# The last group's routing ahead of the first expert unit, the counts and weights behind the first wave

**Trace summary.** The page is one execution under the profiler, slowest core; times in us unless marked ns, Lnnn a source line. Parts: engine busy times, 40 slices in busy tenths (PEclk is TensorE's granted clock), DMA queues, the critical chain, the costliest instruction groups (busy, mean ns, idle before and its releaser), DMA issues.

```text
span 237.6 us, 3172 instructions
## 1 busy us (share of the span) xinstructions
PE 162.0 (68%) x1022; PEld 135.4 (57%) x1022; DVE 158.8 (67%) x412; ACT 88.4 (37%) x147; POOL 83.3 (35%) x87
## 2 busy tenths in 40 slices
PE   3996410079769400499999998987899999994000
PEld 2542310079659300268788886865698999994000
DVE  5838889747898815579997867367537755566332
ACT  2775297513834200535753617112722222220000
POOL 1674777100000037885001010625152400570570
PEclk9999555559999965569999999799858999999655
DMA  6999998499994503332000000202911589766664
GB/s 191 323 426 347 422 420 363 151 376 411 379 331 158 197 25 90 88 87 68 0 3 1 0 0 0 79 33 81 334 55 46 177 243 282 225 204 202 221 178 131
DMA packets 26754, 43.64 MB, mean 184 GB/s; under 512 B 2288, under 2 KB 22896, under 8 KB 25072
## 3 DMA queue, kind: packets, MB, share of 16 engines
q1 hardware_dynamic: 23664, 35.04, 41.5%
q0 software_dynamic: 3072, 8.39, 11.2%
HBM read 24.55 MB, written 18.87 MB: 183 GB/s over the span
## 4 chain that ended last, share of the span: by engine, by line
PE 51%; issue 14%; POOL 11%; DVE 9%; DMA 8%; ACT 2%; POOLq 2%; SPq 0%; DVEq 0%; ACTq 0%
PE O L1101 10%; PE O L1090 6%; PE XT L1076 6%; PE PV L1155 5%; PE PG L1155 5%; POOL rows_by_expert L385 5%; PE PQ L1155 5%; POOL work L389 3%; PE O L1168 3%; PE XT L992 2%; PE XT L968 2%; POOL ring L389 2%; DVE xa_lo L762 2%; PE PV L1000 2%; PE RT L1024 2%
## 5 line engine op out<-in xcount | busy, mean ns | idle before, releaser
L385 POOL DMA_INDIRECT rows_by_expert<-xf,row x32 | 31.7, 991 | 29.7 <-DVE row L691 21.6
L389 POOL DMA_INDIRECT ring<-results_by_expert,row x16 | 16.3, 1021 | 49.0 <-issue 49.0
L1076 PE MATMUL XT<-ident,ring 128*128 128x128 f32 x128 | 21.3, 297 | 17.1 <-DMA ring<-rows_by_expert 17.0
L1101 PE MATMUL O<-w_exp,xw_hi 128*128 128x256 f32 x128 | 32.7, 295 | 0.1
L1101 PE MATMUL O<-w_exp,xw_lo 128*128 128x256 f32 x128 | 31.2, 284 | 0.0
L778 DVE TENSOR_TENSOR xf<-O,scale_b 128x512 f32<-128x512 f32 x32 | 22.0, 687 | 11.6 <-PE O L1101 9.3
L1076 PEld LDWEIGHTS XT<-ident,ring 128*128 128x128 f32 x128 | 16.5, 155 | 17.4 <-DMA ring<-rows_by_expert 17.4
L382 POOL TENSOR_TENSOR rstd<-var_eps,neg_half 128x4 f32<-128x4 f32 x12 | 12.4, 1033 | 39.8 <-DVE var_eps L651 39.7
L389 POOL DMA_INDIRECT work<-results_by_expert,row x16 | 16.2, 1011 | 27.9 <-DMA results_by_expert<-xf 15.8
L1101 PEld LDWEIGHTS O<-w_exp,xw_hi 128*128 128x128 f32 x128 | 24.9, 195 | 0.4 <-issue 0.3
L1101 PEld LDWEIGHTS O<-w_exp,xw_lo 128*128 128x128 f32 x128 | 25.0, 195 | 0.0
(11 more groups left out here) (130 smaller groups left out, 352.2 us busy)
## 6 DMA issues: line engine op xcount, KB each, us to landing
w_mask<-in_masks_T SPq DMA_DIRECT2D x8, 1024.0 KB, 22.8
ring<-rows_by_expert SPq DMA_DIRECT2D x16, 512.0 KB, 6.3
results_by_expert<-xf SPq DMA_DIRECT2D x14, 512.0 KB, 3.9
rows_by_expert<-w_mask SPq DMA_DIRECT2D x4, 1024.0 KB, 12.7
xt<-in_x SPq DMA_DIRECT2D x4, 512.0 KB, 5.9
out_x<-xt SPq DMA_DIRECT2D x8, 256.0 KB, 2.5
work<-in_att_w SPq DMA_DIRECT2D x1, 1024.0 KB, 13.5
results_by_expert<-xf SPq DMA_DIRECT2D x4, 256.0 KB, 2.1
```

What stands on the lines that cost most here:

```text
L385: pool.indirect_dma_start(xs_dram, bass.IndirectOffsetOnAxis(ap=row[:, t:t + 1], axis=0), xf[:, t, :], None, bounds_check=LAST_ROW, oob_is ...
L389: pool.indirect_dma_start(yt[L][:, t, :], None, ys_dram, bass.IndirectOffsetOnAxis(ap=row[:, t:t + 1], axis=0), bounds_check=LAST_ROW, oob ...
L1076: ins = pe.transpose(XT[b][:, at:at + P], xs[:, 2 * m + s, k * P:(k + 1) * P], ident[:, :])
L1101: ins = pe.matmul(O[b][:, s * D:(s + 1) * D], part[:, b, at:at + P], w_exp[:, (2 * (2 * q + s) + h) % E, k, :], start=(h == 0 and k == 0 a ...
```

**Starting point.**

| what | value |
|---|---|
| median of 3 runs | 240.19 us (238.92 to 240.72) |
| the profiled execution: own time, span | 239.33 us, 237.6 us |
| PE, DVE, ACT, POOL busy | 162.0, 158.8, 88.4, 83.3 us |
| chain that ended last, from 150 us on: PE O L1101 (second layer's products) | 27.3% |
| granted TensorE clock, 171 to 178 us; 178 to 183; 183 to 208 | 0.50; 0.76; 1.00 |
| PE busy, 183 to 196; 196 to 208; 208 to 220; 220 to 237 us | 13.00; 11.96; 8.68; 0.00 us |
| POOL: first takes of wave 1; flag read; first takes of wave 2 | 203.71; 219.70; 221.80 us |
| one `low_rows` of the second layer (DVE L764), mean | 690 ns |

**Reference program.**

```python
def ffn(x):                                  # x is already normalised
    probs = softmax(x @ router_w.T)
    top1_w, top1_idx = max(probs), argmax(probs)
    w = clip(round(weight / 0.5), -1, 1) * scale[:, None]
    # each token by its own expert alone
    return (x @ (w * expert_masks[top1_idx]).T) * top1_w

x = x + 0.5 * ffn(layernorm(x))
x = x + memory(layernorm(x))
x = x + 0.5 * ffn(layernorm(x))
```

**Change tried.** On VectorE `choose` and `number` of the last group stand ahead of both `low_rows`; the flag and the weights stand behind the eight units of the first wave. On TensorE the last group's `ranks` stand ahead of `product(1, 0)`, and `counts` stands behind the first wave. SyncE waits for the second wave's scatter after chunk 0 of results instead of chunk 1, and spreads the loads of its rows, one for each chunk.

```diff
--- before.py
+++ after.py
@@ -299,11 +299,9 @@
                     if L == 0 and c + SLOTS < CHUNKS:
                         load_rows(L, c + SLOTS)
                     send_results(L, c)
-                    if L == 1 and c == 1:
+                    if L == 1 and c == 0:
                         scattered_wave(sp, 1)
-                        load_rows(L, WAVE_CHUNKS)
-                        load_rows(L, WAVE_CHUNKS + 1)
-                    if L == 1 and 1 < c < WAVE_CHUNKS:
+                    if L == 1 and c < WAVE_CHUNKS:
                         load_rows(L, WAVE_CHUNKS + c)
 
             def rounds(L):
@@ -939,15 +937,15 @@
             norm_bias("F", GROUPS + 3, GROUPS + 3)
             choose(1, 2)
             number(1, 2)
+            choose(1, 3)
+            number(1, 3)
             low_rows(1, 0)
-            choose(1, 3)
             low_rows(1, 1)
-            number(1, 3)
+            units(0, WAVE_UNITS)
             too_many(1)
             set_flag(1)
-            units(0, 2)
             top_weights(1)
-            units(2, PAIRS)
+            units(WAVE_UNITS, PAIRS)
             rounds(1)
             for t in range(TILES):
                 add_ffn(1, t, out_done)
@@ -1223,11 +1221,12 @@
             rows_transposes(1, 0)
             rows_transposes(1, 1)
             ranks_before(1, 3)
+            ranks(1, 3)
             pe.wait_ge(x2_done, 2 * GROUPS)
             product(1, 0)
-            ranks(1, 3)
+            units(1, WAVE_UNITS)
             counts(1)
-            units(1, PAIRS)
+            units(WAVE_UNITS, PAIRS)
             rounds(1)
 
 
```

**Forecast.** TensorE was taken as the limit from 178 us to the last unit's end. Terms: 2.1 - 1.2 + 0.55 - 0.24 = 1.2 us later, with clock and weights/flag about 1.7 us together; forecast 241.8 us, range 240.1 to 243.4.

**Effect.** Slower: a run takes 0.65% more time than it did.

The kernel after takes 241.16 us (median of 22 runs, 240.19 to 243.33), the kernel before 239.74 us over 22 runs (238.05 to 241.21). The ratio is 1.0065, 95% interval 1.0042 to 1.0089: slower by about 1.55 us, which is within 1% (the two medians by themselves differ by 1.42 us). The profiled execution took 241.21 us, with a span of 239.5 us.

The account below looks back on a forecast made before the run.

Parts of the forecast that it names:

- TensorE sets the end: From 178 us to the last unit's end TensorE is the limit; shifting its units shifts the end by as much.
- The first product 2.1 us later: Ahead of the first product: choice and numbering precede the low part, so it starts at about 180.0 instead of 177.88.
- 1.2 us less behind the first product: Between the first product's end and the counts' end, 1.2 us of ranks, waiting and counts are removed.
- come back behind the first wave with 0.55 us: Behind the first wave on TensorE: the counts return there and add 0.55 us.
- A wait of 0.24 us for the second wave's rows saved: At the second wave's first unit: its rows come earlier, which saves the 0.24 us wait.
- The clock rises later against the product: At the first product: after an idle stretch the clock rises later against the product, for another 0.2 to 0.7 us.
- Weights and flag: On VectorE behind unit 7: they may hold up unit 9 by 0 to 0.3 us.
- The clock rising at the same moment as before: Strongest opposite case: clock rises at 180.1, first product takes 1.9 us instead of 3.23; with quicker transfers, 239.6 us.
- quicker transfers: In the second wave: assumed together with the unchanged clock rise to reach 239.6 us; no separate size given.

**Why the prediction was right, and where two of its terms were not.**

The prediction was slower by 1.6 us, within 1%; measured is a ratio of 1.0065 (1.0042 to 1.0089), about 1.55 us, and 241.16 us against the 241.8 us forecast, which stood on 240.19 us for the kernel before (239.74 us over 22 runs). That the totals agree so closely is in part luck: the middles of the forecast's own terms add up to 1.8 us, its text says about 1.7 us, and its last line comes to 1.6 us.

The main cause of the loss: VectorE chooses the last group's experts and numbers its tokens ahead of the first unit's low part (the subtraction whose result the first product multiplies), so TensorE stands still for 1.74 us, starts the first product 1.94 us later, and then runs it at half clock to its end. With this front half alone (choice, numbering and ranks ahead; counts, flag and weights where they stood) the kernel took 1.0066 of the time before (1.0038 to 1.0095), as much as with the whole change. With it undone and all else kept it took 0.9962 (0.9935 to 0.9990). And with only the numbering put back behind the first low part it took 0.9969 (0.9936 to 1.0002). So the numbering on VectorE, ahead of the first low part, is the part that costs, and not the choice, nor the ranks (the matmuls that the numbering reads) ahead of the product on TensorE. With the low part first the product started 1.72 us earlier, more than the 1.0 us of numbering: ahead of the numbering VectorE had also waited 0.52 us for the ranks.

Point by point:

- **TensorE sets the end.** Right. In the traces the differences on TensorE sum to +1.50 us at the moment when GpSimd reads the flag behind the last results, and the time moved by about 1.55 us. From the scaling of the last product's results to that reading it is 2.92 us in both.
- **The first product 2.1 us later, by the choice and the numbering ahead of its low part.** Right in its path, a little oversized: measured 1.94 us.
- **1.2 us less behind the first product, as ranks, wait and counts leave that place.** Right, measured 1.19 us: the transposes follow it at once.
- **The counts (matmuls that add up the tokens per expert) come back behind the first wave with 0.55 us.** Oversized: 0.41 us in the chain behind the first wave. The forecast took the 0.55 us that the trace before showed for them, where TensorE had just stood still.
- **A wait of 0.24 us for the second wave's rows saved, as those come earlier.** The wait is gone, but the scatter was not needed for it. With the front half undone the last group's scatter started as late as before (10.5 us behind the start of the logits, against 10.95 us before and 7.75 us after), and the wait at the second wave's first unit was gone there too. What is left as its reason is SyncE's new order, in which the first load of the second wave's rows no longer stands behind the second chunk of results (it starts 16.75 us behind the logits with the front half undone, 18.53 us before); that order was in every run of a changed kernel, and was not tried by itself.
- **The clock rises later against the product, 0.2 to 0.7 us.** Right: the first product took 3.75 us instead of 3.23, and the granted clock stayed at 0.50 until its end. That the idle stretch puts off the rise is borne out by a run: with 14 extra matmuls in that stretch, and the product starting no earlier, it took 2.58 us, and the ratio fell from 1.0065 to 1.0025 (0.9999 to 1.0051). The traces say the same: in the two kernels with 1.74 us of standing still the clock stayed at 0.50 for 13.65 us, in the four others for 10.24 us. Against the filled stretch the clock is worth 1.17 us in the product and about 1 us of the whole time, give or take 0.8 us. The 0.52 us against the kernel before is less, as half clock took part of the product there too.
- **Weights and flag, moved on VectorE behind the first wave's eight units, hold up unit 9 (the second of the next wave) by 0 to 0.3 us.** Right and small: its product went on about 0.1 us late, and the whole second wave with all behind it took 0.12 us longer.
- **The clock rising at the same moment as before**, which would have made it 239.6 us, did not happen: it rose 11.50 us behind the start of the last group's logits, and before 8.19 us behind it. The forecast put that moment of before at 180.1 us, where the trace has 180.35. Its 239.6 us also holds about 0.5 us for quicker transfers, for which it gave no row.

The two halves do not add. The front half alone costs 0.66% and the half put behind the first wave (counts, flag, weights) alone gains 0.38%, yet both together cost 0.65%; all three include SyncE's new order. Before, the ranks, a wait of 0.5 us for the numbering and the counts made a gap of 1.19 us behind the first product. The half behind the wave alone cuts it to 0.18 us, by taking the counts and with them the wait away, and pays 0.41 us for the counts later; that is 0.60 us, and with the 0.24 us wait at the second wave 0.84 us of the gain of about 0.9 us. The front half alone cuts it to 0.41 us, by ranking and numbering earlier. The wait can be gained once only, and with no standstill ahead of them the counts take 0.41 us in either place, so behind the front half the other half gains nothing more.

The Trainium skill, "TensorE: Matmul & The Clock Gate", section "What's actually happening", names two states of the clock gate, half rate and full, and no ratio between them in the events it measured. The traces agree: the stretch with a mean of 0.82 before (180 to 181 us) is one in which the passes' starts go from 0.21 us apart to 0.12 us, with nothing between, so the middle value is a mean over both.

**What to carry to other kernels.**

Moving work from behind a critical engine to in front of it pays only if the helper engine's chain is not what that engine waits for next: look at the order of the helper, and put what releases the critical engine (here one 0.7 us subtraction) ahead of what only serves later stages. When a gap before dense matmuls cannot be avoided, count the clock too, not the gap alone. And test the halves of a change one at a time: here one half, together with SyncE's new order, was a gain and the other hid it.

**What the runs showed of the hardware.**

Standing still just before dense work cost TensorE clock as well as the time itself. In the two traces with 1.74 us of standing still the granted clock stayed at 0.50 for 13.65 us, and the product of 16 passes behind it took 3.75 and 3.38 us. With the same stretch filled with small bf16 matmuls the clock stayed there for 10.24 us and the product took 2.58 us; where it followed the ranks at once these were 10.24 and 2.77 us. Being busy did not bring the clock back at once: in the kernel before, TensorE was busy for 7.94 of the 8 us from 172 to 180 us at 0.50.

The moment at which the clock falls is not fixed by the program: with the same work up to the first product it fell 2.05 us ahead of the last group's logits in the kernel before and 2.99 us ahead in the one with the front half undone. The rise came 10.24 us behind the fall in both, so the product took 3.23 us in the one and 2.78 us in the other. A single profile therefore tells the size of such a term to no better than about half a microsecond.
